# Whole float32 operands in attention, and shared tiles with the weights as the stationary side

## What was changed

Two things are changed. In attention, the layer norm's transpose, the q, k and v weights, q, k, v and the probabilities are each kept as one float32 tile, without a low part, and each split product becomes one float32 product. Shared tiles are computed in pairs: the step of the first tile makes inner columns 0 to 127 of 256 tokens and that of the second inner columns 128 to 255, with slices of the weights stationary and the tokens moving. What comes out has the inner width on the partitions, so it goes into the output product as it is, from a new ring of buffers (`wide`). Tiles of experts stay as they were.

```diff
+WIDE_BUFS = 6
...
-ATTN_IN_ONLY = ([(48 + 4 * c, "qk", c) for c in range(4)] + [(51 + 4 * c, "qk_high", c) for c in range(4)]
-                + [(54 + 4 * c, "qk_low", c) for c in range(4)] + [(66 + 2 * c, "v", c) for c in range(4)]
-                + [(70 + 4 * c, "v_high", c) for c in range(2)] + [(73 + 4 * c, "v_low", c) for c in range(2)])
+ATTN_IN_ONLY = ([(45 + 5 * c, "qk", c) for c in range(4)] + [(48 + 5 * c, "qk_out", c) for c in range(4)]
+                + [(64 + 2 * c, "v", c) for c in range(4)] + [(68 + 4 * c, "v_out", c) for c in range(2)])
...
+def shared_no(g):
+
+    u, kind, j = TILES[g]
+    return u * T + j
...
+def pair_end(n):
+    return tile_of_shared(n | 1)
...
-            hidden = i - 1 if g0 <= i - 1 < g1 else None
+            hidden = i - 1 if g0 <= i - 1 < g1 and TILES[i - 1][1] == EXPERT else None
...
+        wide = sb("wide", [P, WIDE_BUFS, 2 * P])
...
-        attT_hi = sb("attT_hi", [P, S], F32R)
-        attT_lo = sb("attT_lo", [P, S], F32R)
+        attT = sb("attT", [P, S])
         prob = sb("prob", [P, 2, S])
-        qkT_hi = sb("qkT_hi", [P, 2, S], F32R)
-        qkT_lo = sb("qkT_lo", [P, 2, S], F32R)
-        v = sb("v", [P, T, 2, D], F32R)
-        probT_hi = sb("probT_hi", [P, 2 * 4 * P], F32R)
-        probT_lo = sb("probT_lo", [P, 2 * 4 * P], F32R)
+        qkT = sb("qkT", [P, 2, S])
+        v = sb("v", [P, T, D])
+        probT = sb("probT", [P, 2 * 4 * P])
...
         def hidden_of(g, c):
+            if TILES[g][1] == SHARED:
+                n = shared_no(g)
+                return wide[:, (n // 2 * 2 + c) % WIDE_BUFS, n % 2 * P:(n % 2 + 1) * P]
             return hidT[:, HIDDEN_TURN[g] % TURNED_BUFS, c * P:(c + 1) * P]
...
                 if what == "qk":
                     m, h = k // 2, k % 2
-                    pe.wait_ge(lnT_lo_done, 2 * n + 2)
+                    pe.wait_ge(attT_done, 2 * b + h + 1)
...
-                    split_matmul(ps[:, qk_bank(k), :], wqkv_hi[:, ws], wqkv_lo[:, ws], attT_hi[:, hs], attT_lo[:, hs]
-                                 ).then_inc(qk_ps, 1)
+                    nc.tensor.matmul(ps[:, qk_bank(k), :], wqkv[:, m * D:(m + 1) * D], attT[:, half(h)],
+                                     start=True, stop=True).then_inc(qk_ps, 1)
...
-                        last = split_matmul(ps[:, v_bank(c), t % 4 * D:(t % 4 + 1) * D], attT_hi[:, ts], attT_lo[:, ts],
-                                            wqkv_hi[:, 2 * D:3 * D], wqkv_lo[:, 2 * D:3 * D])
+                        last = nc.tensor.matmul(ps[:, v_bank(c), t % 4 * D:(t % 4 + 1) * D], attT[:, t * P:(t + 1) * P],
+                                                wqkv[:, 2 * D:3 * D], start=True, stop=True)
...
+            def shared_products(i, u, j):
+
+                q, c = j // 2, j % 2
+                wait(lnT_lo_done, 2 * u + q // (T // 4) + 1)
+                if i >= 2:
+                    wait(hid_done, i - 1)
+                tokens = slice(2 * q * P, 2 * (q + 1) * P)
+                hi, lo = (w[:, tokens] for w in lnT_of(u))
+                for part in range(2):
+                    at = E * W_EXPERT + part * F + c * P
+                    last = split_matmul(ps[:, MID_BANK + i % 2, part * F:(part + 1) * F],
+                                        weights[:, at + MID_HI:at + MID_HI + P], weights[:, at + MID_LO:at + MID_LO + P],
+                                        hi, lo)
+                last.then_inc(mid_ps, 1)
...
                 if slot == RESULTS and g0 <= g < g1:
-                    wait(hidT_done, g + 1)
+                    if TILES[g][1] == SHARED:
+                        wait(hid_done, pair_end(shared_no(g)) + 1)
+                    else:
+                        wait(hidT_done, expert_no(g) + 1)
...
-                        split_matmul(score_bank(i)[:, ks], qkT_hi[:, 0, qs], qkT_lo[:, 0, qs],
-                                     qkT_hi[:, 1, ks], qkT_lo[:, 1, ks], stop=ks.stop < (i + 1) * P)
+                        nc.tensor.matmul(score_bank(i)[:, ks], qkT[:, 0, qs], qkT[:, 1, ks],
+                                         start=True, stop=ks.stop < (i + 1) * P)
...
-                            last = both_matmul(ps[:, O_BANK + q % 2, 0:2 * D], probT_of(m)[0][:, js],
-                                               probT_of(m)[1][:, js], v[:, j].rearrange("p w d -> p (w d)"),
-                                               start=j == 0, stop=j == q)
+                            last = nc.tensor.matmul(ps[:, O_BANK + q % 2, 0:D], probT_of(m)[:, js], v[:, j, :],
+                                                    start=j == 0, stop=j == q)
...
-                if what == "qk_low":
-                    dve.wait_ge(qk_hi_done, 4 * b + k + 1)
-                    nc.vector.scalar_tensor_tensor(qkT_lo[:, k // 2, half(k % 2)], ps[:, qk_bank(k), :],
-                                                   bias_qk[:, k // 2:k // 2 + 1],
-                                                   qkT_hi[:, k // 2, half(k % 2)].bitcast(F32), ALU.add, ALU.subtract
-                                                   ).then_inc(qk_lo_done, 1)
-                if what == "v_low":
-                    dve.wait_ge(v_hi_done, 2 * b + k + 1)
-                    low(v[:, 4 * k:4 * k + 4, 1, :], ps[:, v_bank(k), :].rearrange("p (t d) -> p t d", d=D),
-                        v[:, 4 * k:4 * k + 4, 0, :]).then_inc(v_lo_done, 1)
...
-                    nc.vector.tensor_tensor(hid[:, i % 2, :], silu[:, i % 2, :], ps[:, MID_BANK + i % 2, F:2 * F], ALU.mult
+                    if TILES[i][1] == SHARED:
+                        n = shared_no(i)
+                        to = wide[:, n % WIDE_BUFS, :]
+                        if n >= WIDE_BUFS:
+                            dve.wait_ge(y_ps, pair_end(n - WIDE_BUFS) + 1)
+                    else:
+                        to = hid[:, i % 2, :]
+                        if i >= 2 and TILES[i - 2][1] == EXPERT:
+                            dve.wait_ge(turned_ps, HIDDEN_TURN[i - 2] + 1)
+                    nc.vector.tensor_tensor(to, silu[:, i % 2, :], ps[:, MID_BANK + i % 2, F:2 * F], ALU.mult
                                             ).then_inc(hid_done, 1)
...
-                        low(lo[:, 0:w], ps[:, pt_bank(m), 0:w], hi[:, 0:w]).then_inc(pT_lo_done, 1)
...
-            def add_low(b, q):
-
-                to = x[:, b * T + q, :]
-                ready()
-                nc.vector.scalar_tensor_tensor(to, ps[:, O_BANK + q % 2, D:2 * D], rinv[:, q:q + 1], to, ALU.mult, ALU.add
-                                               ).then_inc(o_done, 1)
```

More of the change, by code:

```diff
@@ L81 @@
               + [(20 + 2 * t, "ln", t) for t in range(T)]
-              + [(30 + 8 * h, "transpose", h) for h in range(2)] + [(33 + 8 * h, "high", h) for h in range(2)]
-              + [(36 + 8 * h, "low", h) for h in range(2)])
+              + [(30 + 8 * h, "transpose", h) for h in range(2)] + [(33 + 8 * h, "high", h) for h in range(2)])
+LOW_PARTS = [(36 + 8 * h, "low", h) for h in range(2)]
 ROUTE_ONLY = [(40, "score", 0), (41, "score", 1), (48, "score", 2), (49, "score", 3), (52, "score_hi", 0),
@@ L125, in tile_of_expert, with tile_of_shared @@
     return TILES.index((n // SLOT_TILES, EXPERT, n % SLOT_TILES))
+def shared_no(g):
+    u, kind, j = TILES[g]
+    return u * T + j
+def tile_of_shared(n):
+    return TILES.index((n // T, SHARED, n % T))
+def pair_end(n):
+    return tile_of_shared(n | 1)
 def last_shared(u):
@@ L177, in program @@
     moments = [p for p in NORM_PARTS if p[1] not in ("ln", "transpose", "high", "low")]
-    turning = sorted((p for p in NORM_PARTS if p[1] in ("ln", "transpose", "high", "low")), key=lambda p: p[0])
+    turning = sorted((p for p in NORM_PARTS + LOW_PARTS if p[1] in ("ln", "transpose", "high", "low")), key=lambda p: p[0])
     chosen = [(at - 40, what, k) for at, what, k in ROUTE_ONLY]
@@ L391, in build, with lnT_of @@
         small_qk, small_v = ps[:, 1, FC * D:FC * D + 2 * D], ps[:, 2, 0:D]
-        def lnT_of(kind, u):
-            return (lnT_hi[u % 2], lnT_lo[u % 2]) if kind == ROUTE else (attT_hi, attT_lo)
+        def lnT_of(u):
+            return lnT_hi[u % 2], lnT_lo[u % 2]
         ps_scores = ps[:, SIDE_BANK + 2, 0:T * 2 * E].rearrange("p (t w e) -> p t w e", w=2, e=E)
@@ L443, in wait_side_bank @@
             if kind == ROUTE:
-                eng.wait_ge(lnT_lo_done, 2 * NORMS.index((ROUTE, u)) + k + 1)
+                eng.wait_ge(lnT_lo_done, 2 * u + k + 1)
             elif kind == ATTN_IN:
-                eng.wait_ge(v_lo_done, 2 * u + k + 1)
+                eng.wait_ge(v_done, 2 * u + k + 1)
             elif kind == ATTN:
@@ L650, in setup @@
                 nc.scalar.copy(out_part(E), small_out)
-                nc.scalar.activation(wqkv_hi[:, 0:D], small_qk[:, 0:D], ACT.Copy, scale=SCALE)
-                nc.scalar.copy(wqkv_hi[:, D:2 * D], small_qk[:, D:2 * D])
-                nc.scalar.copy(wqkv_hi[:, 2 * D:3 * D], small_v).then_inc(small_hi, 1)
```

(72 more changed lines are left out.)

36 lines of the change are left out of this document (15 added, 21 removed).

## The computation

```python
x = x + 0.5 * ffn(layernorm(x))
x = x + attn(layernorm(x))
x = x + 0.5 * ffn(layernorm(x))

def attn(x):
    q, k, v = split(x @ W_qkv.T + b_qkv, 3)
    score = where(causal, q @ k.T, -inf)
    return softmax(score / sqrt(128)) @ v

def ffn(x):
    scores = x @ router                        # [tokens, 8]
    gate = sigmoid(scores) of the top 2 experts, nothing for the others
    routed = sum over the token's 2 experts e:
        (silu(g x @ w_in[e]) * (g x @ w_swiglu[e])) @ w_out[e]      # g: the gate of e
    shared = (silu(x @ win_sh.T) * (x @ wsw_sh.T)) @ wout_sh.T      # inner width 256
    return shared + routed
```

## Baseline

| | before |
|---|---|
| time, median of 3 runs | 624.0 us (622.9 to 626.91) |
| the profiled execution | 624.76 us, its span 623.0 us |
| TensorE matmul busy | 539.0 us (87% of the span), 3529 entries |
| TensorE weight load busy | 460.9 us (74%) |
| VectorE busy | 410.8 us (66%) |
| ScalarE busy | 366.7 us (59%) |
| GpSimd busy | 292.0 us (47%) |
| chain that ended last | TensorE 63%, VectorE 18%, issue 8%, ScalarE 5%, DMA 3% |
| granted TensorE clock, mean | 0.964 of full speed |

### Its profile

The page is one execution under the profiler, slowest core; times in us unless marked ns, Lnnn a source line. Parts: engine busy times, 40 slices in busy tenths (PEclk is TensorE's granted clock), DMA queues, the critical chain, the costliest instruction groups (busy, mean ns, idle before and its releaser), DMA issues.

```text
span 623.0 us, 12250 instructions
## 1 busy us (share of the span) xinstructions
PE 539.0 (87%) x3529; PEld 460.9 (74%) x3529; DVE 410.8 (66%) x1538; ACT 366.7 (59%) x1104; POOL 292.0 (47%) x291
## 2 busy tenths in 40 slices
PE   2468897997889899889999798999798979999993
PEld 2356786876778788678788687887587869888882
DVE  4578858659568876577775778675788574445453
ACT  3145575754665677445776355875365758876751
POOL 1067642178777310177510377500577137747154
PEclk9989999988999999979999989999799989998997
DMA  8911221523421220311220322221122124373243
GB/s 238 323 34 52 81 69 32 157 72 98 122 56 53 61 77 6 80 43 53 85 74 0 86 52 71 62 65 46 56 52 76 53 90 132 99 207 90 65 116 101
DMA packets 76560, 52.72 MB, mean 85 GB/s; under 512 B 5968, under 2 KB 72400, under 8 KB 76496
## 3 DMA queue, kind: packets, MB, share of 16 engines
q1 hardware_dynamic: 68304, 35.14, 19.9%
q0 software_dynamic: 8192, 16.79, 9.1%
HBM read 26.35 MB, written 25.56 MB: 83 GB/s over the span
## 4 chain that ended last, share of the span: by engine, by line
PE 63%; DVE 18%; issue 8%; ACT 5%; DMA 3%; POOL 2%; SPq 1%; POOLq 0%; ACTq 0%; DVEq 0%
PE ps L898 13%; PE ps L770 10%; PE ps L771 9%; PE ps L772 9%; PE ps L919 6%; PE ps L777 4%; PE ps L776 3%; PE ps L954 3%; DVE hid L1205 3%; PE ps L914 3%; POOL gath L587 2%; PE ps L796 2%; DVE tiles_f L1129 2%; ACT silu L697 2%; DVE top_at L1089 1%
## 5 line engine op out<-in xcount | busy, mean ns | idle before, releaser
L898 PEld LDWEIGHTS ps<-weights_out,hidT 128*128 128x128 f32 x992 | 147.2, 196 | 51.3 <-issue 25.8
L898 PE MATMUL ps<-weights_out,hidT 128*128 (+1 forms) x992 | 161.9, 287 | 17.9 <-DVE x L1213 16.5
L1205 DVE TENSOR_TENSOR hid<-silu,ps 128x256 f32<-128x256 f32 x248 | 103.8, 418 | 89.0 <-ACT silu L697 87.5
L587 POOL DMA_INDIRECT gath<-slot_out,slot x128 | 122.5, 957 | 80.1 <-issue 60.7
L697 ACT ACTIVATE silu<-ps 128x256 f32<-128x256 f32 x248 | 95.4, 385 | 95.9 <-PE ps L772 95.1
L565 POOL DMA_INDIRECT slots<-xg,slot x128 | 127.3, 994 | 45.6 <-issue 38.0
L717 ACT COPY hidT<-ps 128x256 f32<-128x256 f32 x248 | 92.8, 374 | 56.0 <-PE ps L919 49.9
L576 POOL TENSOR_TENSOR xg<-ln,gate 128x1024 f32<-128x1024 f32 x16 | 30.0, 1895 | 176.4 <-DVE gate L1119 155.3
L919 PE MATMUL ps<-ident,hid 128*128 128x128 f32 x496 | 97.3, 278 | 6.1 <-DVE hid L1205 6.1
L770 PE MATMUL ps<-weights,rowsT_hi 128*128 x184 | 89.3, 485 | 11.0 <-DVE rowsT_lo L1001 10.7
L1001 DVE TENSOR_TENSOR rowsT_lo<-ps,rowsT_hi 128x128 fp32r<-128x128 f32 x184 | 52.9, 288 | 65.0 <-ACT rowsT_hi L719 63.8
(11 more groups left out here) (137 smaller groups left out, 992.4 us busy)
## 6 DMA issues: line engine op xcount, KB each, us to landing
xs<-slots SPq DMA_DIRECT2D x40, 256.0 KB
slot_out<-yb SPq DMA_DIRECT2D x8, 768.0 KB, 4.4
slot_out<-yb SPq DMA_DIRECT2D x8, 704.0 KB, 4.4
x<-in_L_attn_x SPq DMA_DIRECT2D x4, 512.0 KB, 6.8
slots<-yb SPq DMA_DIRECT2D x4, 512.0 KB, 6.4
slots<-xg,slot POOLq DMA_INDIRECT x128
gath<-slot_out,slot POOLq DMA_INDIRECT x128
out<-x SPq DMA_DIRECT2D x8, 256.0 KB, 4.0
```

What stands on the lines that cost most here:

```text
L587: nc.gpsimd.indirect_dma_start(out=gath[:, u % 2, t, k, :], out_offset=None, in_=y_d[u % 2][:, :], in_offset=bass.IndirectOffsetOnAxis(ap= ...
L898: last = nc.tensor.matmul(ps_y, hidden_of(g, c), out_weights_of(g, c), start=c == 0, stop=c == FC - 1)
L1205: nc.vector.tensor_tensor(hid[:, i % 2, :], silu[:, i % 2, :], ps[:, MID_BANK + i % 2, F:2 * F], ALU.mult).then_inc(hid_done, 1)
```

## Expected

The prediction took TensorE to bound the kernel nearly everywhere the change acts. About 9 us from shared tiles and 3 to 4 us from attention summed to 12 us, giving 612 us, range 602 to 620.

## Measured

Change in run time: -0.95%.

| | before | after |
|---|---|---|
| time, median (11 runs each) | 624.54 us | 618.87 us (617.02 to 621.27) |
| ratio to before | | 0.9905 (95%: 0.9887 to 0.9922) |
| the profiled execution | 624.76 us, span 623.0 us | 617.47 us, span 615.7 us |
| mean granted TensorE clock of it | 0.964 | 0.950 |

The change gains 5.9 us (0.0095 x 624.5, interval 4.9 to 7.1), a little less than half of the 12 us that were forecast. The time lies inside the range, and the gain of 0.95% in the class within 1%, to which the forecast gave a chance of 0.12.

A forecast was written before the change was run, and what follows sets the result against it.

The forecast's parts named there:

- the class within 1%: Whole kernel: a time within 1% of before, chance 0.12; faster by over 1% had 0.82, slower by over 1% 0.06.
- the attention term: Attention: 1 us net a unit, from 3 us saved on low parts less dearer float32 products; 3 to 4 us in all.
- the shared term: Shared tiles: transposes and the copy behind them go, 0.22 us less for each of about 40 tiles, or 9 us.
- 40 shared tiles times 0.22 us: Shared tiles: a step falls from 1.46 us to 0.72 + 0.52 = 1.24 us, about 40 times, or 9 us.
- The count: Of 64 shared tiles the last 16 don't count and some 8 of the first 16 hide behind routing, leaving about 40.
- The float32 products: Attention: scores, per 512 columns, go from 0.72 to about 0.96 us, 2 us more a unit; queries and keys 1 us more.
- The low parts: Attention: VectorE's low parts leave waits ahead of query products, in late steps and above all at attention's end; 3 us a unit.
- the last 16 shared tiles: Kernel's end: they don't count, since the last gathers start at 596.49 whatever these tiles do and run to the span's end.
- the forecast's way to a slower kernel: Shared steps: six weight loads of 0.19 us don't hide, a step takes 1.66 us, and with four-pass scores unpaid 636 us.
- TensorE's work in a shared step: Shared tiles: six products of 256 columns at 0.12 us plus 0.52 us of output products, 1.24 us, 0.22 us less.

## Afterwards

### Why the prediction was wrong in the size of the gain and in where it came from

In this part the attention part means the whole float32 operands in attention without the new shared tiles, the shared part means shared tiles in pairs with the weights stationary and attention as before, and a pass means eight shared tiles with a routing between them.

**The main cause of the measured time.** The whole gain, and more, is the attention part: alone it took 616.7 us, 0.987 of the kernel before, 8 to 9 us less. The shared part, which was to bring 9 of the 12 us, brought 0.9 us alone (ratio 0.9985, interval 0.9967 to 1.0003), and on top of the attention part it cost 2.7 us (619.43 us against 616.71 on one chip). 8 to 9 less 3 is the 5 to 6 us that were measured. That this lies inside the forecast's range is in part luck: the attention term was some 5 us too small, the shared term 8 us too large by the run with the shared part alone and 12 by the loss on top of the attention part.

**The step that failed: 40 shared tiles times 0.22 us, on the ground that TensorE bounds the kernel nearly everywhere the change acts.** The 0.22 us itself was right as TensorE's work: in the tail, a step without a wait went from 1.37 to 1.16 us. Four things around it were wrong.
- The waits in the step. Every other step in the tail waits, 1.46 us before and 1.40 us after; after the change its output product stands until VectorE has read the last output (586.57 to 586.70). On the mean a step went from 1.42 to 1.28 us, so 0.14 us and not 0.22.
- The count. Of the first 16 shared tiles the forecast counted 8. No gain is seen there: the first silu of the routed tiles behind them starts at 67.5 us before, at 65.7 and 68.7 us in the two profiles with both parts, at 66.8 and 67.5 us with the attention part alone.
- The place. The other 32 tiles stand in passes in which a routing is computed. There eight tiles went from 14.3 to 13.9 us at full clock, 0.05 us a tile, while TensorE's busy time fell from 13.2 to 12.0 us. VectorE's queue holds the addition of the shared output and the routing's own 3.76 us from scores to member mask, unchanged. Behind the pass, TensorE waits for the first exponential of the attention 6.4 us before and 6.5 us after, with VectorE busy for over 6 of it. With two thirds of the shared products left out, TensorE's busy time in the pass fell further, to 9.9 us, but the pass only to 13.5 us, some of it clock; its waits for VectorE doubled from 1.8 to 3.6 us.
- The clock, which the forecast put at nothing. TensorE's granted clock fell from full speed to half after stretches in which it waited for VectorE; in the changed kernel the wait ahead of the first exponential has 2.8 us of TensorE's busy time in 6.5 us. The shared part makes TensorE less busy ahead of that wait too (86% of the pass in place of 92%), and every kernel with it had more time at half clock: 64 us against 45 when it is alone, 62 to 67 against 34 on top of the attention part, 74 with two thirds of its products left out. The middle of an attention, from its first exponential to its last, took 17.6 us at full clock, 19.6 and 20.3 us at a mean clock of 0.86 and 0.83 in the changed kernel.

What the clock costs is seen where one program ran at two clocks. With the attention part alone, the stretch from the fourth pass to the end of the last attention took 218.9 us at a clock of 0.98 and 225.3 us at 0.95, 6.4 us more for the same work (on two chips, on which the kernel before differs by 0.8 us, the other way round). With both parts it took 223.2 and 222.9 us at 0.94, between the two: at a like clock the shared part saves 2 us there. At full clock each of the three passes in that stretch is 0.4 us shorter, and the pass ahead of it 1.0 us, so 2.2 us of saving on the path. Over the 24 executions of the kernel before, 0.01 of mean clock goes with 2.1 us. Between the attention part alone and both parts lie 0.026; 0.003 of it is behind the last tiles, where it costs nothing (half clock from 604.9 us to the end of the span, 10.8 us, against 7.1 us with the attention part alone). The rest, 0.023, is an estimated 5 us, against the saving of 2.2 us; the measured loss of 2.7 us lies near the difference.

The Trainium skill, in "TensorE: Matmul & The Clock Gate", section "What's actually happening", says that a monitor sets this clock by how busy TensorE has been recently, and that the throttled state is the default. The trace agrees: the falls came after waits, and with less work in the shared tiles there was more half clock, not less. The same page's section "HAM oscillation — how this bites in real kernels" takes half of the throttled time as its cost for a kernel of its own; by that the additional 28 to 33 us with both parts would be an estimated 14 to 16 us, while the runs show a net loss of 2.7 us, behind a saving of 2.2: part of the half clock lies where something else binds.

**The attention term, 3 to 4 us, was right in its sign and less than half of its size.** It measured 8.2 and 8.9 us.
- The float32 products were priced too high: per 512 columns 0.96 us against 0.72, for scores, queries and keys 3 us a unit. Measured between routed tiles, a step is 0.68 us longer with a split product of 512 columns in it and 0.86 us longer with a float32 one, so 0.18 us more and not 0.24, 0.7 us for the four of a unit. A float32 product of 128 columns costs 0.22 us (eight in 1.79 us) and not 0.26. With the scores in three products again the middle of an attention fell by 1.0 us at full clock (17.6 to 16.6), where the forecast had 2 us. In all the middle rose by 0.7 us (16.9 to 17.6).
- The low parts were worth more in the tiles than in the attention: the routed tiles with the query, key and value parts between them went from 42.1 to 40.3 us at full clock, 1.8 us a unit; the end of an attention gave only 0.3 us (6.7 to 6.4).
- The clock rose, from 0.964 to 0.972: with the attention part alone the middle took 17.6 us at full clock where the kernel before took 18.2 at 0.87.

The rows for the price of a query or key product, from output product to output product of a routed tile: first the kernel before, a step with such a product (2.15 us) and one without (1.47 us); then the kernel after, one without (1.47 us) and one with (2.33 us):

```profile
233.51 0.61 PE L898 MATMUL ps<-weights_out,hidT 128*128 x4
...
235.66 0.60 PE L898 MATMUL ps<-weights_out,hidT 128*128 x4
...
237.13 0.61 PE L898 MATMUL ps<-weights_out,hidT 128*128 x4
```

```profile
224.28 0.61 PE L931 MATMUL ps<-weights_out,hidT 128*128 x4
...
225.75 0.61 PE L931 MATMUL ps<-weights_out,hidT 128*128 x4
...
228.08 0.61 PE L931 MATMUL ps<-weights_out,hidT 128*128 x4
```

**What held.** That the last 16 shared tiles count for little: from the last routed silu to the end of the span it is 35.6 us before and 34.9 after. That weight loads hide under 256 columns, so that the forecast's way to a slower kernel did not come. And TensorE's work in a shared step.

**What stays open.** Why the clock fell ahead of one attention and not of another, in one execution, behind waits of the same length; and what took back the 4 us of the cheaper scores in four of five executions. That the clock carries the 2.7 us rests on the clocks and times of all runs and on the stretches shown; no run set the clock, and the nearest to it is one program whose two executions differ in the clock and in the chip. Within the kernel with both parts the time does not follow the clock: 17 executions at 0.944 to 0.952 took 617.0 to 621.3 us without a trend, so some 4 us of scatter have another cause, which no run here shows.

### What to carry to other kernels

Before counting what a step saves on the engine that looks full, see which queue the step waits in at the place where it stands: here a step with 0.21 us less work for TensorE gave 0.05 us where VectorE had a routing in its queue. Work taken from TensorE that doesn't shorten its stretch lowers its busy share, and the clock may take back more than was saved, in the next stretch that TensorE does bind: compare the granted clock of all executions, not only the time. When two changes are made together, run each alone: here one of them would have been better left out.

### What the runs showed of the hardware that was not expected

- The time of one program can follow its clock from execution to execution: with attention's float32 operands alone 614.15 us at 0.980 and 623.07 us at 0.960. It needn't: with both changes 617.02 us at 0.949 and 621.27 us at 0.952.
- A float32 product of 512 columns adds 0.86 us to a step, and the three float32r products that stand for it 0.68 us. The gap between two starts alone misleads: ahead of a split product two transposes seem to take 0.14 us (592.70 to 592.84 in the kernel before) and the product behind them 0.32 us (to 593.16), while the last two products take 0.48 us together. So add up whole steps, from one instruction to the same one of the next step.
- Less work for TensorE came with a lower clock: a mean of 0.946 to 0.949 with both changes, and 0.940 with two thirds of the shared products left out.
